# Vision-transformer block on one core: the last batch's exponential scores in two PSUM buffers, in an order of their own

## The chip, the cores and the metric

One NeuronCore of a Trainium2 chip runs the whole kernel in one launch. The metric is the device time of one execution in microseconds (us). The kernel before was run three times: 481.43, 482.00 and 482.85 us, median 482.0 us.

## What is computed

The input x has 16 batches of 256 x 64 complex numbers. A state-space kernel generation turns it into h, 16 batches x 256 tokens x 256 features. Then come attention with 16 heads over 4 key/value heads of width 16, and a feed-forward network with squared ReLU and a routed part that is taken only where a gate is one:

```python
dA = (1.0 + dtA / 2) / (1.0 - dtA / 2)
h = 2.0 * jnp.einsum('chn,hnl->chl', C * B[None], jnp.exp(jnp.log(dA)[:, :, None] * jnp.arange(L))).real
q, k, v = projections of _layernorm(h), rotary tables on q and k
probs = jax.nn.softmax(einsum('bthd,bshd->btsh', q, k) * scale, axis=2)
h = h + (einsum('btsh,bshd->bthd', probs, v) @ Wo.T + bo)
x2 = _layernorm(h)
out = h + _sq_relu(x2 @ Ws1) @ Ws2 + out_routed      # out_routed: top-2 gates, truncated
```

## The kernel before

All engine programs are written by hand, with semaphores between them; each engine runs its instructions in the order written. A first stage (some 100 us) generates h in `h_feat`. After it the 16 batches (b = 0 to 15, `CH` = 16) go through a software pipeline of steps: in step s, attention of batch s (exponentials and weighted values) runs beside the row maxima of batch s+1, the projections and rope of batches s+2 and s+3, and the closing chain of batch s-1 ("post"). Attention of a batch has 8 units (u), each of two heads. The parts that matter here, with the PE line of each in the profile:

- `max_scores(b, u)` (L488) writes scores of a unit into `max_ps`, two PSUM banks; DVE (VectorE) takes the row maximum of each bank (`row_max`, L1310). The 16 maxima of a batch are split into bf16 parts on POOL, transposed on PE (fill "mt", L558), copied on ACT (L842) and placed by one DMA of SP's queue (`place_max`, L336, region<-max_t) as three more rows of the query stack.
- `exp_scores(b, u)` (L504) writes the scores, with the maximum already subtracted through those rows, into `exp_ps`, two other PSUM banks; ACT (ScalarE) takes the exponential of all 1024 columns (`exponentials`, L851) into `probs`, and counts `exp_done`. `exp_scores(b, 0)` waits for the placed maxima; unit u waits for the exponentials of unit u-1, since all units share `exp_ps`.
- `values(b, g)` (L521) multiplies two units' probabilities by the values into `ctx_ps`; ACT copies `ctx_ps` to `ctx_raw` after g = 1 and g = 3 (`take_ctx`, L859).
- The closing chain of a batch: t4a/t4b (transposes, L565), division by the sums on DVE (L1334, L1337), t5 (transposes, L469), ACT copy (L832), wo0/wo1 (L574), addition and statistics on DVE (L1321, L1293), t6 (transposes, L469), ACT copy (L836), up (L583), ACT ReLU (L839), DVE square (L1369), down (L588), DVE addition (L1326) and the store to `out`.
- These fills share three PSUM banks (`misc`) in turn. `bank_table` derives the turn from the order of `AHEAD` and of `FILLS` in each step; a fill waits until the one three places before it in that table has been taken.

The order around the change: PE, ACT and DVE run `step(s)` for s = 1 to 15 (`STEPS[:-1]`), then `last_batch()`. Step 15 has no maxima, projections or "mt" left to do: it holds the 8 exponential units of batch 15 and the closing chain of batch 14 in the places where every step has them. `last_batch` then runs the closing chain of batch 15, cut into halves of 128 tokens (lines L605, L612, L618, L623, L628 on PE; L938, L943, L948, L953 on ACT; L1475, L1484, L1491 on DVE), with `busy` (L453), transposes of the identity that nothing reads, ahead of and behind t4 of batch 15. Last come the choice of gates (`choose`, L1399 to L1406, on DVE: one call for batches 0 to 14 and one for batch 15), the check whether any token is routed, and the last two stores.

```python
after(pe, exp_done, UNITS * b + u)          # exp_scores: its buffer must have been read
```

Of the kernel before, what the change touches and what calls it, by code (L numbers as in the profile page):

```python
# [65 lines left out]
STEPS = range(1, CH + 1)  # L66
# [4 lines left out]
         ("qkv1", 3), ("mt", 1))  # L71

# [5 lines left out]
def bank_table():  # L78

    order = list(AHEAD) + [(name, s + SHIFT[name]) for s in STEPS for name in FILLS if is_batch(s + SHIFT[name])]  # L80
    return {f: (i % MISC, order[i - MISC] if i >= MISC else None) for i, f in enumerate(order)}
# [12 lines left out]
def vit_block_kernel(nc, xh, log_dt, pole, wqkv, bqkv, wo, bo, ws1, ws2, w1, w2, wr,  # L94
                     cos_t, sin_t, ident_d, out):
    with ExitStack() as ctx:
# [175 lines left out]

        def bank(name, b):
            return misc[bank_of[name, b][0]]
# [3 lines left out]
        def _(sp):  # L278
# [87 lines left out]
            for s in STEPS:  # L366
                step(s)
# [22 lines left out]
        def _(pe):  # L390
# [102 lines left out]
            def exp_scores(b, u):  # L493

                if not is_batch(b):
                    return
                if u == 0:
                    pe.wait_ge(max_row[b % 2], 16 * (b // 2 + 1))
                if (b, u) == (0, 0):
                    pe.wait_ge(max_red, 2 * (UNITS + 2))  # L500
                after(pe, exp_done, UNITS * b + u)
                for n, j, i in heads_of(u):
                    for t in range(TT):
                        last = pe.matmul(exp_ps[:, i, SEQ * t:SEQ * (t + 1)],  # L504
                                         k_stack[b % STACKS][0:KROWS, j, P * t:P * (t + 1)],
                                         q_stack[b % STACKS][0:KROWS, n, :], start=True, stop=True)
                last.then_inc(exp_mm, 1)
# [84 lines left out]
            def last_batch():  # L592
# [3 lines left out]
                pe.wait_ge(max_red, 2 * UNITS * CH)  # L596
                values(b, 3)
                busy(max_ps[:, 0], 5)
                fill("t4a", b)
                fill("t4b", b)  # L600
                busy(max_ps[:, 1], 2)
# [6 lines left out]
                for t in range(TT):  # L608
                    pe.wait_ge(taken[f"t4{'ab'[t]}"], b + 1)
                    pe.wait_ge(last_ct, t + 1)  # L610
                    for k in range(2):
                        ins = pe.matmul(bank(f"wo{t}", b)[:, 0:DL], ctx_t[:, k, halves(t)], wo_sb[:, k, :],  # L612
                                        start=(k == 0), stop=(k == 1))
                    ins.then_inc(filled[f"wo{t}"], 1)
                for t in range(TT):
# [15 lines left out]
            def step(s):  # L631
# [29 lines left out]
                exp_scores(s, 6)  # L661
                values(s, 2)
                fill("mt", near)
                max_scores(late, 0)
# [48 lines left out]
            for s in STEPS[:-1]:  # L713
                step(s)
# [30 lines left out]
        def _(act):  # L745
# [98 lines left out]
            def exponentials(b, u):  # L844
# [6 lines left out]
                act.activation(probs[g % 2][:, 2 * half:2 * half + 2, :], exp_ps[:], ACT.Exp, scale=SCALE) \  # L851
# [102 lines left out]

            for s in STEPS[:-1]:
                step(s)
# [14 lines left out]
        def _(pool):  # L971
# [39 lines left out]
            def inverse_std2(b):  # L1011
# [3 lines left out]
                pool.wait_ge(ag2, 2 * b + 2)  # L1015
                pool.tensor_tensor(var_eps[1][:], mean_var[1][b % 2][:, :, 1], eps_tile[:], ALU.add).then_inc(ve2, 1)  # L1016
# [100 lines left out]
            for s in STEPS:  # L1117
                step(s)
# [3 lines left out]
        def _(dve):  # L1122
# [342 lines left out]
            def last_batch():  # L1465

                b = CH - 1
                halves = lambda t: slice(P * t, P * (t + 1))
                take("t4a", b)
                take("t4b", b)  # L1470
                dve.wait_ge(ag2, 2 * b)
# [9 lines left out]
                dve.wait_ge(filled["down"], b)  # L1481
# [4 lines left out]
                choose(b, CH)  # L1486
# [7 lines left out]
            for s in STEPS[:-1]:  # L1494
                step(s)
            choose(0, CH - 1)
# [80 lines left out]
```

## Time and profile before

| | |
|---|---|
| three runs | 481.43, 482.00, 482.85 us; median 482.0 |
| the profiled execution | 481.79 us |
| its span (first to last instruction) | 479.4 us |
| mean granted TensorE clock | 0.988 |
| busy: PE, DVE, ACT, POOL | 428.9, 379.8, 286.1, 220.4 us |

The span is the stretch between the first and the last instruction that the profiler saw, and 2.4 us shorter than the execution's own time. An engine's busy time says how full it was; which of them set the end is told by the chain of work that ended last. A timeline row gives the start and the duration of a run of like instructions, and in brackets how long the engine had been idle and on whom it waited.

### The profile page before, as it was taken

How to read it: one execution, taken by the hardware profiler on the slowest of the kernel's cores; microseconds unless marked ns; L12 is line 12 of the kernel's file. 1: busy time of each engine (PE TensorE's matmuls, PEld its weight loads, DVE VectorE, ACT ScalarE, POOL GpSimd, SP SyncE). 2: the span in 40 equal slices, each digit the busy share in tenths (PEclk: the TensorE clock that was granted, in tenths of full speed). 3: DMA queues.
4: the chain of work that ended last, by engine and by line, in shares of the span. 5: the costliest groups of instructions: out<-in, count | busy, mean ns of one | idle time of the engine just before them, and what ended most of it. 6: DMA issues, size and time to landing. Idle time of an engine off the chain costs nothing.

```text
span 479.4 us, 10224 instructions
## 1 busy us (share of the span) xinstructions
PE 428.9 (89%) x3545; PEld 309.2 (65%) x3545; DVE 379.8 (79%) x829; ACT 286.1 (60%) x447; POOL 220.4 (46%) x404
## 2 busy tenths in 40 slices
PE   0759888997788999999999999999999999999875
PEld 0458888884653767666676766667676666656443
DVE  6999999967795878778787878878787877867245
ACT  1289888871235757656575756566575666565651
POOL 4014455525747274564547356554736556311011
PEclk9959999999999999999999999999999999999999
DMA  6990000003840314143322404332240423320011
GB/s 195 249 188 6 0 0 0 0 1 53 113 86 2 72 58 96 42 101 63 91 67 64 104 26 105 64 93 57 73 106 25 106 61 95 65 65 23 25 45 44
DMA packets 33516, 32.71 MB, mean 68 GB/s; under 512 B 4736, under 2 KB 30784, under 8 KB 33216
## 3 DMA queue, kind: packets, MB, share of 16 engines
q1 hardware_dynamic: 33024, 31.81, 27.9%
q10 hardware_dynamic: 448, 0.33, 0.7%
q8 instruction: 26, 0.43, 0.4%
q14 instruction: 18, 0.15, 0.1%
HBM read 5.87 MB, written 8.39 MB: 30 GB/s over the span
## 4 chain that ended last, share of the span: by engine, by line
PE 64%; DVE 20%; issue 5%; ACT 4%; DMA 3%; DVEq 1%; SPq 1%; POOL 0%; POOLq 0%
PE rest_ps L521 12%; PE exp_ps L504 11%; PE max_ps L488 10%; PE rest_ps L542 7%; PE rest_ps L574 6%; DVE region L1262 6%; DVE neg_max L1310 4%; DVE region L1254 4%; PE rest_ps L583 3%; PE rest_ps L469 3%; PE rest_ps L588 3%; PE rest_ps L565 2%; PE rest_ps L548 1%; ACT arena L851 1%; DMA k_stack<-arena 1%
## 5 line engine op out<-in xcount | busy, mean ns | idle before, releaser
L1310 DVE TENSOR_REDUCE neg_max<-max_ps 128x2 f32<-128x512 f32 x246 | 157.1, 681 | 28.5 <-PE max_ps L488 28.5
L851 ACT ACTIVATE arena<-exp_ps 128x1024 f32<-128x1024 f32 x128 | 131.4, 1026 | 79.7 <-PE exp_ps L504 79.5
L504 PE MATMUL exp_ps<-region,k_stack 99*128 99x256 bf16 x512 | 77.3, 273 | 2.2 <-ACT arena L851 1.4
L488 PE MATMUL max_ps<-k_stack,region 96*128 96x256 bf16 x492 | 75.5, 273 | 3.4 <-DMA k_stack<-arena 1.6
L521 PE MATMUL rest_ps<-arena,tokens 128*17 128x256 f32 x1024 | 67.7, 382 | 2.3 <-ACT arena L851 2.3
L992 POOL TENSOR_TENSOR region<-region 128x448 f32<-128x448 f32 x32 | 35.8, 1140 | 57.1 <-DVE region L1254 57.1
L488 PEld LDWEIGHTS max_ps<-k_stack,region 96*128 96x128 bf16 x492 | 44.1, 98 | 24.2 <-DVE neg_max L1310 5.6
L504 PEld LDWEIGHTS exp_ps<-region,k_stack 99*128 99x128 bf16 x512 | 47.0, 97 | 18.9 <-issue 4.2
L542 PE MATMUL rest_ps<-wqkv_sb,h_feat 128*128 128x392 f32 x128 | 46.9, 494 | 0.2 <-DVE tokens L1345 0.2
L1059 POOL TENSOR_TENSOR arena<-arena 128x512 bf16<-128x512 f32 x15 | 17.3, 1156 | 56.8 <-ACT arena L879 56.8
L521 PEld LDWEIGHTS rest_ps<-arena,tokens 128*17 128x17 f32 x1024 | 23.5, 96 | 28.5 <-issue 14.1
L1254 DVE TENSOR_TENSOR region<-arena 128x896 f32 (+1 forms) x32 | 38.0, 1225 | 2.3 <-issue 2.2
L1016 POOL TENSOR_TENSOR var_eps<-mean_var,eps_tile 128x2 f32<-128x2 f32 x16 | 3.1, 196 | 73.2 <-DVE mean_var L1298 59.6
L1041 POOL TENSOR_TENSOR arena<-tokens,cos_sb 128x320 f32<-128x320 f32 x30 | 24.4, 813 | 24.9 <-DVE tokens L1345 19.1
L400 PE MATMUL max_ps<-region 128*128 128x128 f32 x256 | 30.6, 278 | 4.0 <-DVE region L1262 3.3
L400 PE MATMUL exp_ps<-region 128*128 128x128 f32 x256 | 30.7, 278 | 3.2 <-DVE region L1262 3.2
L574 PE MATMUL rest_ps<-wo_sb,arena 128*128 128x264 f32 x120 | 33.2, 399 | 0.0
L859 ACT COPY arena<-rest_ps 128x512 f32<-128x512 f32 x31 | 18.2, 586 | 24.6 <-PE rest_ps L521 24.6
L400 PEld LDWEIGHTS max_ps<-region 128*128 128x128 f32 x256 | 29.2, 192 | 5.6 <-issue 4.3
L400 PEld LDWEIGHTS exp_ps<-region 128*128 128x128 f32 x256 | 29.2, 192 | 4.7 <-issue 3.7
L542 PEld LDWEIGHTS rest_ps<-wqkv_sb,h_feat 128*128 128x128 f32 x128 | 22.0, 190 | 10.9 <-DVE tokens L1345 0.4
L1262 DVE TENSOR_TENSOR region<-h_all,rest_ps 128x768 f32 (+1 forms) x32 | 28.9, 943 | 0.1
(198 smaller groups left out, 728.2 us busy)
## 6 DMA issues: line engine op xcount, KB each, us to landing
region<-arena SPq DMA_DIRECT2D x94, 128.0 KB, 3.4
x_keep<-arena SPq DMA_DIRECT2D x16, 256.0 KB, 2.3
out<-h_all SPq DMA_DIRECT2D x15, 256.0 KB, 2.1
k_stack<-arena SPq DMA_DIRECT2D x94, 32.0 KB, 3.0
h_all<-in_xh SPq DMA_DIRECT2D x1, 2048.0 KB, 13.4
h_all<-in_xh SPq DMA_DIRECT2D x2, 1024.0 KB, 20.3
arena<-region SPq DMA_DIRECT2D x2, 512.0 KB, 10.4
arena<-h_feat SPq DMA_DIRECT2D x1, 448.0 KB, 7.0
```

The costliest lines, as they stand in the source:

```text
L400: last = pe.matmul(banks[:, h, :], r1[:, h, :], l[:, h, :], start=(n == 0), stop=(n == 1))
L488: last = pe.matmul(dst[:, i, SEQ * t:SEQ * (t + 1)], q_stack[b % STACKS][0:STACK, n, P * t:P * (t + 1)], k_stack[b % STACKS][0:STACK, j, : ...
L504: last = pe.matmul(exp_ps[:, i, SEQ * t:SEQ * (t + 1)], k_stack[b % STACKS][0:KROWS, j, P * t:P * (t + 1)], q_stack[b % STACKS][0:KROWS, n ...
L521: last = pe.matmul(ctx_ps[COL * j:COL * j + VW, SEQ * (g % 2):SEQ * (g % 2 + 1)], tokens[:, b % TOKENS, t, QK_HEADS + j, :], probs[g % 2][ ...
L542: last = pe.matmul(dst[:, 0:QKV + NE], h_feat[:, b, t, k, :], wqkv_sb[:, k, :], start=(k == 0), stop=(k == 1))
L574: last = pe.matmul(dst[:, 0:DL], ctx_t[:, k, P * t:P * (t + 1)], wo_sb[:, k, :], start=(k == 0), stop=(k == 1))
L851: act.activation(probs[g % 2][:, 2 * half:2 * half + 2, :], exp_ps[:], ACT.Exp, scale=SCALE) \
L992: pool.tensor_tensor(r1[:, part], r1[:, part], r2[:, part], ALU.add).then_inc(summed, 1)
L1041: pool.tensor_tensor(rc, heads, table(cos_sb, 0, HD), ALU.mult).then_inc(rope_m, 1)
L1254: dve.tensor_tensor(prod[half][r].rearrange("p (h i j) -> p h i j", h=n, i=8)[:, :, 1:8, :], xs, ys, ALU.mult).then_inc(multiplied, 1)
L1262: dve.tensor_tensor(prod[half][2 + r].rearrange("p (h c a) -> p h c a", h=n, c=CH)[:, :, :, 1:A_N], xs, ys, ALU.mult).then_inc(multiplied, 1)
L1310: dve.tensor_reduce(neg_max[b % 2][:, :, i, g, c], src[:, i, :].rearrange("p (t k) -> p t k", t=TT), AX.X, ALU.max, negate=True).then_inc( ...
```

## The change

It has four parts.

1. Step 15 leaves `step` and is written out in `last_batch`, in an order of its own. In batch 15 the odd units of `exp_scores` write to `max_ps` (free since the last maxima), the even ones to `exp_ps`, and unit u > 0 waits for the exponentials of unit u-2 only. All 8 units and `values(15, 0..3)` go ahead of t6, up and down of batch 14; up of batch 14 now comes behind t4a/t4b of batch 15, and down of batch 14 between wo0/wo1 and t6 of batch 15. ACT and DVE follow in the same order; SP's queue keeps its order.
2. `STEPS` ends at step 14 and the table `TAIL` gives the turn of the `misc` banks for the rest. wo0/wo1 of batch 15 get the bank wait written out, POOL gets a wait for its own earlier result.
3. In step 13 the first maxima of batch 15, `max_scores(15, 0)`, come ahead of `values(13, 2)` and "mt" of batch 14 instead of behind them (in step 14 the same move finds no work).
4. Both `busy` calls of `last_batch` (7 transposes) go, and `choose` covers batches 0 to 13 first and 14 to 15 last instead of 0 to 14 and 15.

```diff
+        def exp_bank(b, u):
+            return max_ps if b == CH - 1 and u % 2 else exp_ps
...
-                after(pe, exp_done, UNITS * b + u)
+                after(pe, exp_done, UNITS * b + u - int(b == CH - 1 and u > 0))
...
-                values(b, 3)
-                busy(max_ps[:, 0], 5)
+                values(b - 1, 3)
+                exp_scores(b, 0)
+                exp_scores(b, 1)
+                fill("t4a", b - 1)
+                fill("t4b", b - 1)
+                exp_scores(b, 2)
+                exp_scores(b, 3)
+                values(b, 0)
+                exp_scores(b, 4)
+                fill("t5", b - 1)
+                exp_scores(b, 5)
+                values(b, 1)
+                exp_scores(b, 6)
+                fill("wo0", b - 1)
+                exp_scores(b, 7)
+                fill("wo1", b - 1)
+                values(b, 2)
+                values(b, 3)
+                fill("t6", b - 1)
                 fill("t4a", b)
                 fill("t4b", b)
-                busy(max_ps[:, 1], 2)
+                fill("up", b - 1)
...
+                fill("down", b - 1)
...
                 exp_scores(s, 6)
+                if s >= CH - 3:
+                    max_scores(late, 0)
                 values(s, 2)
                 fill("mt", near)
-                max_scores(late, 0)
+                if s < CH - 3:
+                    max_scores(late, 0)
...
+                take_ctx(b - 1, 1)
+                for u in range(4):
+                    exponentials(b, u)
+                exponentials(b, 4)
+                take("t5", b - 1)
+                exponentials(b, 5)
+                take_ctx(b, 0)
+                exponentials(b, 6)
+                exponentials(b, 7)
                 act.wait_ge(pv_mm, 4 * b + 4)
...
+                take("t6", b - 1)
+                take("up", b - 1)
...
+                take("t4a", b - 1)
+                take("t4b", b - 1)
+                choose(0, b - 1)
+                take("wo0", b - 1)
+                take("wo1", b - 1)
+                statistics(b - 1, 1, ("wo0", "wo1"), st2, ag2)
                 take("t4a", b)
                 take("t4b", b)
+                square(b - 1)
...
-                dve.wait_ge(filled["down"], b)
+                take("down", b - 1)
...
-                choose(b, CH)
+                choose(b - 1, CH)
```

The first place is PE in step 15, from the first exponential scores of batch 15. L565 is t4 and L469 t5 of batch 14. Before:

```order
L504 MATMUL exp_ps<-region,k_stack 128x256 x4
L565 MATMUL rest_ps<-ident,arena 128x128 x8
L504 MATMUL exp_ps<-region,k_stack 128x256 x4
L469 MATMUL rest_ps<-ident,ctx_n 128x128 x4
L504 MATMUL exp_ps<-region,k_stack 128x256 x4
L521 MATMUL rest_ps<-arena,tokens 17x256 x8
L574 MATMUL rest_ps<-wo_sb,arena 128x264 x2
L504 MATMUL exp_ps<-region,k_stack 128x256 x4
L574 MATMUL rest_ps<-wo_sb,arena 128x264 x2
L469 MATMUL rest_ps<-ident,h_all 128x128 x4
L504 MATMUL exp_ps<-region,k_stack 128x256 x4
L521 MATMUL rest_ps<-arena,tokens 17x256 x8
```

With the change (L513 is `exp_scores`, L574 t4, L530 `values`, L477 t5, L583 wo):

```order
L513 MATMUL exp_ps<-region,k_stack 128x256 x4
L513 MATMUL max_ps<-region,k_stack 128x256 x4
L574 MATMUL rest_ps<-ident,arena 128x128 x8
L513 MATMUL exp_ps<-region,k_stack 128x256 x4
L513 MATMUL max_ps<-region,k_stack 128x256 x4
L530 MATMUL rest_ps<-arena,tokens 17x256 x8
L513 MATMUL exp_ps<-region,k_stack 128x256 x4
L477 MATMUL rest_ps<-ident,ctx_n 128x128 x4
L513 MATMUL max_ps<-region,k_stack 128x256 x4
L530 MATMUL rest_ps<-arena,tokens 17x256 x8
L513 MATMUL exp_ps<-region,k_stack 128x256 x4
L583 MATMUL rest_ps<-wo_sb,arena 128x264 x2
```

Every second unit now has another buffer, and t5 and wo of batch 14 stand after more units than before.

The second place is PE after that, up to the tail of batch 15. Before (L583 is up and L588 down of batch 14, L453 is `busy`, L565 t4 of batch 15):

```order
L583 MATMUL rest_ps<-arena,ws_sb 128x256 x2
L504 MATMUL exp_ps<-region,k_stack 128x256 x4
L588 MATMUL rest_ps<-ws_sb,hid 128x256 x2
L504 MATMUL exp_ps<-region,k_stack 128x256 x4
L521 MATMUL rest_ps<-arena,tokens 17x256 x8
L504 MATMUL exp_ps<-region,k_stack 128x256 x4
L521 MATMUL rest_ps<-arena,tokens 17x256 x8
L453 MATMUL max_ps<-ident 128x128 x5
L565 MATMUL rest_ps<-ident,arena 128x128 x8
L453 MATMUL max_ps<-ident 128x128 x2
L605 MATMUL max_ps<-ident,ctx_n 128x128 x4
L612 MATMUL rest_ps<-wo_sb,arena 128x264 x4
```

With the change (L477 is t6, L592 up, L597 down of batch 14; L631, L640, L647 are the lines of batch 15's chain that were L605, L612, L618):

```order
L513 MATMUL max_ps<-region,k_stack 128x256 x4
L583 MATMUL rest_ps<-wo_sb,arena 128x264 x2
L530 MATMUL rest_ps<-arena,tokens 17x256 x16
L477 MATMUL rest_ps<-ident,h_all 128x128 x4
L574 MATMUL rest_ps<-ident,arena 128x128 x8
L592 MATMUL rest_ps<-arena,ws_sb 128x256 x2
L631 MATMUL max_ps<-ident,ctx_n 128x128 x4
L640 MATMUL rest_ps<-wo_sb,arena 128x264 x4
L597 MATMUL rest_ps<-ws_sb,hid 128x256 x2
L647 MATMUL exp_ps<-ident,h_all 128x128 x4
```

Up and down of batch 14 moved from between the exponential units into batch 15's chain, and the two runs of L453 are gone.

The third place is PE at the end of step 13, where L488 is `max_scores(15, 0)` and L558 "mt" of batch 14. Before:

```order
L504 MATMUL exp_ps<-region,k_stack 128x256 x4
L521 MATMUL rest_ps<-arena,tokens 17x256 x8
L558 MATMUL rest_ps<-ident_b,max_parts 48x128 x2
L488 MATMUL max_ps<-k_stack,region 128x256 x4
L504 MATMUL exp_ps<-region,k_stack 128x256 x4
```

With the change:

```order
L513 MATMUL exp_ps<-region,k_stack 128x256 x4
L496 MATMUL max_ps<-k_stack,region 128x256 x4
L530 MATMUL rest_ps<-arena,tokens 17x256 x8
L567 MATMUL rest_ps<-ident_b,max_parts 48x128 x2
L513 MATMUL exp_ps<-region,k_stack 128x256 x4
```

The maxima's scores now stand ahead of the weighted values and of "mt".

## Rows read from the trace of the kernel before

**Rows 1.** The page, part 4: shares by engine of the chain that ended last
```profile
PE 64%; DVE 20%; issue 5%; ACT 4%; DMA 3%; DVEq 1%; SPq 1%; POOL 0%; POOLq 0%
```

**Rows 2.** Windows: length; busy PE, PEld, DVE, ACT, POOL; granted clock, DMA share, GB/s
```profile
446.57:464.80 18.23, 14.49 (x128) 8.70 (x129) 6.66 (x21) 10.66 (x13) 1.26 (x4) 1.00 0.09 31
464.80:479.40 14.60, 9.05 (x61) 6.05 (x61) 6.44 (x27) 2.93 (x9) 1.38 (x4) 0.96 0.10 37
```

**Rows 3.** Timeline of last step, PE and ACT: start, us, engine, line, xcount, idle before
```profile
448.12 0.61 PE L504 MATMUL exp_ps<-region,k_stack 99*128 99x256 bf16 x4 [0.49 <-DMA region<-max_t]
...
448.76 1.02 ACT L851 ACTIVATE arena<-exp_ps 128x1024 f32<-128x1024 f32 x1 [0.48 <-PE exp_ps L504]
...
449.84 0.61 PE L504 MATMUL exp_ps<-region,k_stack 99*128 99x256 bf16 x4 [0.24 <-ACT arena L851]
...
452.11 1.06 PE L521 MATMUL rest_ps<-arena,tokens 128*17 128x256 f32 x16
...
453.10 1.16 PE L574 MATMUL rest_ps<-wo_sb,arena 128*128 128x264 f32 x4
...
454.09 0.60 PE L504 MATMUL exp_ps<-region,k_stack 99*128 99x256 bf16 x4
...
454.53 1.06 PE L574 MATMUL rest_ps<-wo_sb,arena 128*128 128x264 f32 x4
```

**Rows 4.** The same timeline, batch 14's own chain inside the last step
```profile
456.87 0.59 ACT L836 COPY arena<-rest_ps 128x512 f32<-128x512 f32 x1 [1.11 <-PE rest_ps L469]
...
458.19 1.13 PE L583 MATMUL rest_ps<-arena,ws_sb 128*128 128x256 f32 x4
...
459.36 0.38 ACT L839 ACTIVATE hid_relu<-rest_ps 128x256 f32<-128x256 f32 x1 [0.44 <-PE rest_ps L583]
459.77 0.43 DVE L1369 TENSOR_TENSOR hid<-hid_relu 128x256 f32<-128x256 f32 x1 [2.47 <-ACT hid_relu L839]
...
460.34 1.10 PE L588 MATMUL rest_ps<-ws_sb,hid 128*128 128x256 f32 x4 [0.59 <-DVE hid L1369]
...
461.48 0.88 DVE L1326 SCALAR_TENSOR_TENSOR h_all<-rest_ps,inv,h_all 128x256 f32<-128x256 f32 x2 [1.29 <-PE rest_ps L588]
```

**Rows 5.** The same timeline, batch 15's tail
```profile
464.81 1.06 PE L521 MATMUL rest_ps<-arena,tokens 128*17 128x256 f32 x16 [1.21 <-ACT arena L851]
...
466.45 1.06 PE L565 MATMUL rest_ps<-ident,arena 128*128 128x128 f32 x8
...
467.94 0.44 PE L605 MATMUL max_ps<-ident,ctx_n 128*128 128x128 f32 x2 [0.21 <-DVE ctx_n L1337]
...
468.99 2.02 PE L612 MATMUL rest_ps<-wo_sb,arena 128*128 128x264 f32 x8
...
470.85 0.38 PE L618 MATMUL exp_ps<-ident,h_all 128*128 128x128 f32 x2
...
473.18 0.28 ACT L953 ACTIVATE hid_relu<-max_ps 128x128 f32<-128x128 f32 x1 [0.33 <-PE max_ps L623]
```

**Rows 6.** The same timeline, first instruction of both choose calls on DVE
```profile
462.27 0.40 DVE L1399 TENSOR_REDUCE arena<-h_all 128x30 f32<-128x240 f32 x1
...
473.70 0.16 DVE L1399 TENSOR_REDUCE arena<-h_all 128x2 f32<-128x16 f32 x1
```

**Rows 7.** Timeline from step 13 into step 14
```profile
423.43 0.61 PE L504 MATMUL exp_ps<-region,k_stack 99*128 99x256 bf16 x4
...
423.97 1.06 PE L521 MATMUL rest_ps<-arena,tokens 128*17 128x256 f32 x16
...
424.95 0.29 PE L558 MATMUL rest_ps<-ident_b,max_parts 128*48 128x128 bf16 x2
```

**Rows 8.** The chain of waits, in order of time: start, us, what
```profile
425.68 2.75 DMA region<-max_t
```

**Rows 9.** Windows, early generation stage, columns as in rows 2
```profile
24.00:28.00 4.00, 0.00 (x0) 0.00 (x0) 3.89 (x10) 3.93 (x4) 0.00 (x0) 0.52 1.03 182
```

**Rows 10.** Timeline of PE after that window
```profile
28.75 6.24 PE L440 MATMUL max_ps<-ident 128*128 128x128 f32 x30 [6.85 <-DVEq L1236]
```

More of the change, by code:

```diff
@@ L65 @@
 SHIFT = dict(t4a=-1, t4b=-1, qa=2, ka=2, t5=-1, wo0=-1, wo1=-1, t6=-1, t1=3, up=-1, qkv0=3, down=-1, mt=1, qkv1=3)
-STEPS = range(1, CH + 1)
+STEPS = range(1, CH - 1)
 AHEAD = (("t1", 0), ("t1", 1), ("t1", 2), ("qkv0", 0), ("qkv1", 0), ("qkv0", 1), ("qkv1", 1), ("qa", 0), ("ka", 0),
@@ L71 @@
          ("qkv1", 3), ("mt", 1))
+TAIL = (("t4a", CH - 2), ("t4b", CH - 2), ("t5", CH - 2), ("wo0", CH - 2), ("wo1", CH - 2), ("t6", CH - 2),
+        ("t4a", CH - 1), ("t4b", CH - 1), ("up", CH - 2), ("wo0", CH - 1), ("wo1", CH - 1), ("down", CH - 2))
 def is_batch(b):
@@ L78, in bank_table @@
 def bank_table():
-    order = list(AHEAD) + [(name, s + SHIFT[name]) for s in STEPS for name in FILLS if is_batch(s + SHIFT[name])]
+    order = list(AHEAD) + [(name, s + SHIFT[name]) for s in STEPS for name in FILLS if is_batch(s + SHIFT[name])] \
+        + list(TAIL)
     return {f: (i % MISC, order[i - MISC] if i >= MISC else None) for i, f in enumerate(order)}
@@ L365, in _ @@
             place_max(1)
-            for s in STEPS:
+            for s in range(1, CH + 1):
                 step(s)
@@ L500, in exp_scores @@
                     pe.wait_ge(max_red, 2 * (UNITS + 2))
-                after(pe, exp_done, UNITS * b + u)
+                after(pe, exp_done, UNITS * b + u - int(b == CH - 1 and u > 0))
+                dst = exp_bank(b, u)
                 for n, j, i in heads_of(u):
                     for t in range(TT):
-                        last = pe.matmul(exp_ps[:, i, SEQ * t:SEQ * (t + 1)],
+                        last = pe.matmul(dst[:, i, SEQ * t:SEQ * (t + 1)],
                                          k_stack[b % STACKS][0:KROWS, j, P * t:P * (t + 1)],
@@ L610, in last_batch @@
                     pe.wait_ge(last_ct, t + 1)
+                    other = bank_of[f"wo{t}", b][1]
+                    pe.wait_ge(taken[other[0]], other[1] + 1)
                     for k in range(2):
@@ L712, in _ @@
             exp_scores(0, 7)
-            for s in STEPS[:-1]:
+            for s in STEPS:
                 step(s)
@@ L850, in exponentials @@
                     after(act, pv_mm, 4 * b + g - 1)
-                act.activation(probs[g % 2][:, 2 * half:2 * half + 2, :], exp_ps[:], ACT.Exp, scale=SCALE) \
+                act.activation(probs[g % 2][:, 2 * half:2 * half + 2, :], exp_bank(b, u)[:], ACT.Exp, scale=SCALE) \
                     .then_inc(exp_done, 1)
@@ L953, in last_batch @@
                     act.activation(hid_relu[:, halves(t)], max_ps[:, t, D:D + P], ACT.Relu).then_inc(last_relu, 1)
-            for s in STEPS[:-1]:
+            for s in STEPS:
                 step(s)
@@ L1015, in inverse_std2 @@
                 pool.wait_ge(ag2, 2 * b + 2)
+                after(pool, rs2, 2 * b)
                 pool.tensor_tensor(var_eps[1][:], mean_var[1][b % 2][:, :, 1], eps_tile[:], ALU.add).then_inc(ve2, 1)
@@ L1116, in _ @@
                 rope(3, t)
-            for s in STEPS:
+            for s in range(1, CH + 1):
                 step(s)
@@ L1492, in last_batch @@
                                              op0=ALU.mult, op1=ALU.add).then_inc(last_out, 1)
-            for s in STEPS[:-1]:
+            for s in STEPS:
                 step(s)
-            choose(0, CH - 1)
             last_batch()
```

## The prediction, as it was put on record

> **What bounds the kernel now.** Times are in us. I read first the chain that ended last [rows 1]: PE holds 64% of it, DVE 20%, ACT 4%. So TensorE is the engine to follow. But that is a mean over the whole kernel, and the change touches only its end, so next come the windows [rows 2]. The step that begins at 446.57 takes 18.23 with PE busy 14.49 and ACT 10.66; the tail behind it takes 14.60 with PE busy 9.05. Neither stretch is full on any engine: there is waiting to be won, and the timeline tells where.
>
> In the last step [rows 3] the reader should see a ring of two. `exp_scores` starts on PE at 448.12, the exponential on ACT at 448.76 lasts 1.02, and only then, at 449.84, may PE write the next unit: one unit takes 1.72 although PE needs 0.44 of it (454.09 to the next instruction at 454.53). Between the units stand pieces of batch 14's closing chain, each waiting for another engine. The step ends for batch 15 with `values(15, 3)` at 464.81 [rows 5], 16.69 after its first `exp_scores`. Behind it comes a tail in which each engine hands one half-batch to the next.
>
> **Part 1: the order of the last step.** With two buffers a unit waits only for the unit two before it, and most of batch 14's chain is out of the way. I add up what PE issues between 448.12 and the new `values(15, 3)`. By its starts in rows 3 a unit of scores takes 0.44, `values` 0.99 (452.11 to 453.10), the first wo 0.99. A fp32 or bf16 group's row is 0.16 longer than the time after which the next starts (0.60 against 0.44), so wo1 is 1.06 - 0.16 = 0.90, t4a with t4b 0.90 (1.06 in [rows 5]), and t5, half as many transposes, 0.45. Sum: 8 x 0.44 + 3 x 0.99 + 0.99 + 0.90 + 0.90 + 0.45 = 9.73.
>
> One wait stays inside. Unit 3 needs the exponential of unit 1. ACT takes unit 0 from 448.76 to 449.78 and unit 1 to 450.80, so unit 3 may start at 450.86 where PE would be ready at 448.12 + 0.88 + 0.90 + 0.44 = 450.34: 0.52. Later waits find their exponential done: unit 4 needs unit 2 (done at 451.82), and PE comes to it after `values(15, 0)` at 452.3; the others have more room. So `values(15, 3)` starts at 448.12 + 9.73 + 0.52 = 458.37. ACT's own sum stays below: 8 x 1.02 and two copies of 0.59 [rows 4] from 448.76 end at 458.10, and `values(15, 3)` needs the last exponential. The two bounds lie 0.2 apart, so the step is now about equally full on both. Against 464.81 this gives **-6.44**. The choice for batches 0 to 13 now runs on DVE inside this step, where DVE is busy 6.66 of 18.23 [rows 2]; seven instructions of at most 0.4 [rows 6] between the divisions of t4 and wo0 of batch 14 are hidden there. Were that cover gone, they would cost some 2.5.
>
> **Part 2: what was moved behind it.** Batch 14's t6, up and down and their copies now lie in batch 15's tail. Moved by -6.44, t4 of batch 15 (466.45, [rows 5]) starts at 460.01; t6 fits between `values` and it, since PE waits there for ACT's copy anyway (464.81 + 0.99 against 466.45, a hole of 0.65 that `busy` partly filled; t6 needs 0.45). Up (1.13 - 0.16 = 0.97, [rows 4]) starts at 460.91 and ends at 461.88, while the first half of L605 would be ready at 467.94 - 6.44 = 461.50: 0.38 late. The ReLU of up starts 1.17 after up (458.19 to 459.36), at 462.08, lasts 0.38, and is queued on ACT ahead of the copies that wo waits for, so the first copy is ready 0.43 later than its shifted time; the second half is hardly touched. I take 0.34 for wo (L612, 468.99). Down stands between wo and L618 (470.85): PE is in order, so its 0.97 adds in full. Together L618 is **+1.31** late against its shifted time. The second half is less late (0.85 by the same sum), but the first half's copy, up and ReLU precede it on every engine, so I let 1.31 stand. DVE's addition for down (0.88) falls where DVE waits for the ReLU of batch 15, between L618 and 473.18, and is hidden; so are the square (0.43) behind the divisions of t4, and t6's copy of 0.59 behind those of `ctx_ps`, since up could not start before 460.91 anyway.
>
> `choose` takes 4 tiles at the end where it took 2. Its first instruction is 0.16 at width 16 and 0.40 at width 240 [rows 6], so 16 more columns are 0.02, for four wide instructions 0.07. The 7 `busy` transposes gone win at most the 0.1 by which they held t4 up; I book nothing.
>
> **Part 3: step 13.** `max_scores(15, 0)`, 0.44 of PE time, comes ahead of `values(13, 2)` (423.97) and "mt" (424.95) [rows 7]. No wait of PE shows in these rows, so "mt", ACT's copy and the DMA that places the maxima all start 0.44 later. That DMA is on the chain with 2.75 [rows 8]; step 14's first `exp_scores` waits for its landing. DVE gets its first maxima of batch 15 earlier, but then waits for PE's next scores, which stand behind step 14's first exponential unit. From there the step runs in order on PE. I find no row where 0.44 would be caught up: **+0.44**. Bounds: 0, if a later wait absorbs it, and 0.6, a whole row of such scores.
>
> POOL's new wait is for its own instruction of a step before, the wo waits for t4 of batch 15 taken long ago: nothing. SP's queue keeps its order; the store of batch 14 is issued some 5 later than before, still ahead of the last stores.
>
> **Sum**: -6.44 + 1.31 + 0.07 + 0.44 = -4.62. Against the profiled execution, 481.79, this is 477.2 (span 474.8). That execution is 0.2 below the median of the three runs, 482.0. About 0.3% (1.4) is what a measurement of this kernel can tell from no change.
>
> **Rivals.**
>
> *A, the tail gives back all of it.* Each engine's share of batch 14's moved chain adds serially to batch 15's: copy 0.59, up 0.97, ReLU 0.38, square 0.43, down 0.97, addition 0.88 [rows 4], 4.22 instead of 1.31: 480.1. For it speaks that a tail of handovers has no slack to hide in; against it that three of the six sit on an engine that waits at that time. Chance 0.13.
>
> *B, step 13 costs nothing*, or its earlier maxima are worth as much as the later DMA: 476.7. For it: DVE's maxima did wait for PE there. Against: the chain goes through the DMA. Chance 0.13.
>
> *C, the second buffer brings no overlap*, so the change does not do what it says: units still take 1.72 each, 13.8 in all, and with 1.0 for a `values` that PE can't fit between them the step is 1.9 shorter; parts 2 and 3 take 1.8 of it: 481.7. Against it: in rows 3 no other wait than that for ACT is seen. Chance 0.04.
>
> *D, slower: TensorE's clock falls.* The 7 transposes kept PE busy just ahead of the tail. The trace shows the granted clock at 1.00 in the last step and 0.96 over the tail [rows 2], and at 0.52 in a window in which PE did nothing for 4 [rows 9]; at that lower level, 1.2 GHz, 30 transposes took 6.24 [rows 10] or 0.21 each, at 2.4 GHz 8 take 1.06. So all PE work doubles. From `values(15, 3)` to the end PE's own part of the chain is 1.0 + 0.9 + 0.4 + 2.0 + 0.4 [rows 5], up with some 1.0 and down with some 0.2 behind the last square, and the moved 1.9, some 7.8: 477.2 + 7.8 = 485.0. It decides from 4.6 of chained PE work at the lower level on. Against it: the fullest stretch now comes right ahead of the tail, and the longest hole of PE that I add is under 1. Chance 0.04.
>
> The Trainium skill, "TensorE: Matmul & The Clock Gate", section "Part 1: The HAM clock gate", says that "the default state is throttled, and activity releases the throttle"; by that rule taking out filler work speaks against this change, and D is what it would make of it. The trace agrees with the rule in its early stage [rows 9, 10]; that the clock would fall in this tail no row shows.
>
> **How the numbers follow.** My forecast has 0.66, A 0.13, B 0.13, C 0.04, D 0.04. The predicted time is the forecast's, 477.2. Below, the range takes in B (476.7), the bound of t4 and of ACT's overlapping exponentials and the spread of the runs: 475.9. Above it reaches to A, 480.1. C and D stay out. Faster by over 0.3% (below 480.6) are the forecast, A and B: 0.92; C is within it, 0.04; D slower, 0.04.
>
> **What would show it.** In the profile after: `values(15, 3)` some 10.2 behind the first `exp_scores` of batch 15, exponentials on ACT nearly back to back in between; from that `values` to the last instruction 15.9 to 16.0 where it was 14.6; up and down of batch 14 as the rows that L605 and L618 stand behind; and step 14's first `exp_scores` waiting some 0.4 longer for its DMA (the 0.49 at 448.12, one step later, should stay). The prediction is wrong if PE still waits for ACT at each unit, if the tail grows by more than 2, or if the granted clock of the last 25 falls below 1.00 while PE still has work.

## The result, and the profile after

| | median, us | runs | ratio to the kernel before, 95% interval |
|---|---|---|---|
| before | 481.79 | 4 (481.43 to 482.85) | |
| changed | 477.85 | 4 (476.57 to 478.51) | 0.9897 [0.9873, 0.9921] |
| changed, again on another chip | 478.14 | 5 (477.55 to 479.74) | 0.9903 [0.9879, 0.9928] |

The change makes the kernel about 1% faster. (The two medians of the first rows alone divide to 0.9918, which lies within the interval of 0.9897.) The profiled execution of the changed kernel took 476.57 us, with a span of 474.1. That is the shortest of its four runs, 1.3 us below their median, so stretches inside the trace are compared below rather than whole times.

The page of the changed kernel, part 4, where rows 1 stood:

```profile
PE 65%; DVE 20%; issue 5%; ACT 4%; DMA 3%; DVEq 1%; SPq 1%; POOL 0%; POOLq 0%; ACTq 0%
```

The shares are as before. Its windows (columns as in rows 2): the last step from the first `exp_scores` of batch 15 to its `values(15, 3)`, then the tail in three pieces.

```profile
448.42:458.69 10.27, 9.99 (x104) 6.70 (x108) 4.45 (x14) 8.84 (x11) 0.00 (x0) 1.00 0.01 2
458.69:466.00 7.31, 7.10 (x55) 5.35 (x48) 4.19 (x16) 2.08 (x6) 1.25 (x4) 1.00 0.11 38
466.00:471.00 5.00, 2.59 (x15) 1.67 (x13) 3.87 (x19) 1.43 (x5) 1.25 (x4) 1.00 0.29 105
471.00:474.10 3.10, 0.19 (x2) 0.09 (x2) 0.45 (x3) 0.00 (x0) 0.00 (x0) 0.57 0.24 85
```

The reader should see that PE is busy 9.99 of 10.27 in the step, where it was 14.49 of 18.23 with its head [rows 2], and 7.10 of the next 7.31. TensorE's granted clock is 1.00 up to 471.00; it is lower only in the last piece, in which PE has one small product left to do.

The timeline of the step (L513 is `exp_scores`, L883 the exponential, L530 `values`):

```profile
448.42 0.61 PE L513 MATMUL exp_ps<-region,k_stack 99*128 99x256 bf16 x4 [0.34 <-DMA region<-max_t]
...
448.87 0.60 PE L513 MATMUL max_ps<-region,k_stack 99*128 99x256 bf16 x4
449.06 1.02 ACT L883 ACTIVATE arena<-exp_ps 128x1024 f32<-128x1024 f32 x1 [0.34 <-PE exp_ps L513]
...
449.99 1.02 ACT L883 ACTIVATE arena<-max_ps 128x1024 f32<-128x1024 f32 x1
...
450.89 1.03 ACT L883 ACTIVATE arena<-exp_ps 128x1024 f32<-128x1024 f32 x1
...
451.06 0.61 PE L513 MATMUL max_ps<-region,k_stack 99*128 99x256 bf16 x4 [0.28 <-ACT arena L883]
...
457.76 1.92 PE L530 MATMUL rest_ps<-arena,tokens 128*17 128x256 f32 x32
```

Against [rows 3], unit 1 follows unit 0 on PE by 0.45 instead of 1.72, and ACT's exponentials start 0.93 and 0.90 apart, less than the 1.02 that each row lasts. The only wait for ACT left stands ahead of unit 3: the row at 451.06 gives 0.28, counted from the end of unit 2's row. The last row holds `values(15, 2)` and `values(15, 3)`; the chain of waits gives both 1.85 together, so the second starts some 0.93 after the first, at 458.69. That is 10.27 after 448.42, against 16.69 before. ACT ends its last exponential at 458.00, 0.69 earlier, so PE sets the length of this step.

The tail (L574 is t4 of batch 15, L592 up and L871 the ReLU of batch 14, L631 t5, L640 wo, L597 down of batch 14, L647 t6 of batch 15, L1542 the last addition, L754 the product that decides on routing):

```profile
460.26 1.06 PE L574 MATMUL rest_ps<-ident,arena 128*128 128x128 f32 x8
...
461.17 1.03 PE L592 MATMUL rest_ps<-arena,ws_sb 128*128 128x256 f32 x4
...
462.03 0.73 PE L631 MATMUL max_ps<-ident,ctx_n 128*128 128x128 f32 x4
462.23 0.38 ACT L871 ACTIVATE hid_relu<-rest_ps 128x256 f32<-128x256 f32 x1 [1.34 <-PE rest_ps L592]
...
462.98 2.02 PE L640 MATMUL rest_ps<-wo_sb,arena 128*128 128x264 f32 x8 [0.21 <-issue]
...
464.83 1.03 PE L597 MATMUL rest_ps<-ws_sb,hid 128*128 128x256 f32 x4
...
465.70 0.60 PE L647 MATMUL exp_ps<-ident,h_all 128*128 128x128 f32 x4
...
469.71 0.88 DVE L1542 SCALAR_TENSOR_TENSOR h_all<-exp_ps,inv,h_all 128x256 f32<-128x256 f32 x2
...
471.39 0.19 PE L754 MATMUL rest_ps<-any_gate 128*1 128x1 f32 x2 [2.18 <-DVE any_gate L1554]
```

From `values(15, 3)` to L640 it is 4.29, against 4.18 before [rows 5]; to L647 7.01 against 6.04 for L618; to the last product (476.68 in the kernel before) 12.70 against 11.87. Down itself takes 0.87, from 464.83 to 465.70. The chain of waits of the changed kernel (start, us, what) shows which half sets the end behind it:

```profile
457.83 1.85 PE rest_ps L530 x32
...
466.19 0.38 ACT arena L991
...
466.62 1.17 PE max_ps L652 x8
...
467.81 0.28 ACT hid_relu L996
```

The first half's copy at 466.19 is now followed by both halves of up in one go, and the ReLU of the second half starts at 467.81, 2.11 after L647. Before it was 2.33 after L618 (470.85 to 473.18, [rows 5]), since there the second half of t6 had to wait for DVE.

Last, the end of step 13 and the start of step 14 (L496 is `max_scores(15, 0)`, L567 "mt"), where rows 7 and 8 stood:

```profile
423.37 0.61 PE L513 MATMUL exp_ps<-region,k_stack 99*128 99x256 bf16 x4
...
423.82 0.60 PE L496 MATMUL max_ps<-k_stack,region 96*128 96x256 bf16 x4
...
425.34 0.29 PE L567 MATMUL rest_ps<-ident_b,max_parts 128*48 128x128 bf16 x2
...
428.82 0.61 PE L513 MATMUL exp_ps<-region,k_stack 99*128 99x256 bf16 x4 [0.48 <-DMA region<-max_t]
```

```profile
426.06 2.72 DMA region<-max_t
```

"mt" comes 1.97 after the sixth exponential unit of batch 13 (unit 6, counted from 0), against 1.52; the DMA takes its 2.72; and step 14 starts 5.45 after that unit. In the kernel before it started at 428.47, 5.04 after.

### The profile page after: what moved, and what is told of

Its sections match the earlier page's. It is cut to its first block, busy times and chain, and to the rows that moved or that the text cites. A ratio compares the mean times of both kernels' runs of the same rounds, so it can differ in the third digit from the quotient of the medians.

```text
span 474.1 us, 10212 instructions
## 1 busy us (share of the span) xinstructions
PE 426.3 (90%) x3538; PEld 309.0 (65%) x3538; DVE 379.3 (80%) x829; ACT 285.0 (60%) x447; POOL 219.8 (46%) x404
## 4 chain that ended last, share of the span: by engine, by line
PE 65%; DVE 20%; issue 5%; ACT 4%; DMA 3%; DVEq 1%; SPq 1%; POOL 0%; POOLq 0%; ACTq 0%
PE rest_ps L530 13%; PE exp_ps L513 11%; PE max_ps L496 10%; PE rest_ps L551 7%; PE rest_ps L583 6%; DVE region L1306 6%; DVE region L1298 4%; DVE neg_max L1354 4%; PE rest_ps L477 3%; PE rest_ps L592 3%; PE rest_ps L597 3%; PE rest_ps L574 3%; PE rest_ps L557 1%; DMA k_stack<-arena 1%; PE rest_ps L546 1%
## 5 line engine op out<-in xcount | busy, mean ns | idle before, releaser
L883 ACT ACTIVATE arena<-exp_ps 128x1024 f32<-128x1024 f32 x124 | 127.3, 1027 | 75.7 <-PE exp_ps L513 75.6
L496 PE MATMUL max_ps<-k_stack,region 96*128 96x256 bf16 x492 | 75.3, 273 | 2.9 <-DMA k_stack<-arena 1.5
L513 PE MATMUL exp_ps<-region,k_stack 99*128 99x256 bf16 x496 | 74.9, 273 | 1.9 <-ACT arena L883 0.9
L530 PE MATMUL rest_ps<-arena,tokens 128*17 128x256 f32 x1024 | 67.5, 382 | 1.9 <-ACT arena L883 1.9
L496 PEld LDWEIGHTS max_ps<-k_stack,region 96*128 96x128 bf16 x492 | 44.4, 98 | 23.1 <-issue 5.1
L513 PEld LDWEIGHTS exp_ps<-region,k_stack 99*128 99x128 bf16 x496 | 45.3, 97 | 18.1 <-issue 5.1
L530 PEld LDWEIGHTS rest_ps<-arena,tokens 128*17 128x17 f32 x1024 | 23.6, 96 | 28.2 <-issue 14.2
L583 PE MATMUL rest_ps<-wo_sb,arena 128*128 128x264 f32 x120 | 33.1, 398 | 0.0
## 6 DMA issues: line engine op xcount, KB each, us to landing
h_all<-in_xh SPq DMA_DIRECT2D x1, 2048.0 KB, 14.4
```

Of the source, the lines that this page charges most:

```text
L496: last = pe.matmul(dst[:, i, SEQ * t:SEQ * (t + 1)], q_stack[b % STACKS][0:STACK, n, P * t:P * (t + 1)], k_stack[b % STACKS][0:STACK, j, : ...
L513: last = pe.matmul(dst[:, i, SEQ * t:SEQ * (t + 1)], k_stack[b % STACKS][0:KROWS, j, P * t:P * (t + 1)], q_stack[b % STACKS][0:KROWS, n, : ...
L530: last = pe.matmul(ctx_ps[COL * j:COL * j + VW, SEQ * (g % 2):SEQ * (g % 2 + 1)], tokens[:, b % TOKENS, t, QK_HEADS + j, :], probs[g % 2][ ...
L583: last = pe.matmul(dst[:, 0:DL], ctx_t[:, k, P * t:P * (t + 1)], wo_sb[:, k, :], start=(k == 0), stop=(k == 1))
```

## Experiments

The whole times of one kernel spread over 1 to 4 us. The last experiment shows that the profiled executions part from each other in the first 140 us, far ahead of the change. So each kernel is also compared over one stretch of its trace, from the sixth exponential unit of batch 13 (423.43 before, [rows 7]) to the product that decides on routing. All in us. The ratios are against the kernel before on the same chip, whose medians were 482.79 and 482.63 us on the chips of the lower rows, so a median is not to be held against the 481.79 of the first row. The third column is the difference to the changed kernel's stretch.

| kernel | stretch | difference | median | ratio, 95% interval |
|---|---|---|---|---|
| before | 53.25 | +5.23 | 481.79 | |
| changed | 48.02 | | 477.85 | 0.9897 [0.9873, 0.9921] |
| changed again | 48.09 | +0.07 | 478.14 | 0.9903 [0.9879, 0.9928] |
| step 13 as it was | 47.61 | -0.41 | 476.46 | 0.9874 [0.9848, 0.9900] |
| one buffer, new order | 52.14 | +4.12 | 481.93 | 0.9983 [0.9966, 1.0001] |
| two buffers, old order | 52.60 | +4.58 | 481.71 | 0.9983 [0.9965, 1.0000] |
| down twice | 48.91 | +0.89 | 478.61 | 0.9911 [0.9889, 0.9933] |
| down between the halves | 47.79 | -0.23 | 476.14 | 0.9870 [0.9853, 0.9887] |
| both, down between and step 13 | 47.29 | -0.73 | 476.50 | 0.9884 [0.9863, 0.9905] |
| `busy` put back | 48.69 | +0.67 | 478.43 | 0.9916 [0.9896, 0.9936] |

### The changed kernel again

> The changed kernel once more, as the partner of the other kernels of this group. Theory (the sum of the prediction, with the sizes its trace showed: last step -6.4, start of it +0.3, tail +0.8): 5.3 us less span than the kernel before, granted clock at 1.00 until the last instruction of TensorE. Rival (the clock): its runs spread more than those of the kernel before because the clock falls inside the tail in some of them; a profile with a longer span would then show a granted clock below 1.00 while TensorE still has work in the last 25 us.

The stretch came out the same to 0.07, and the granted clock is 1.00 from the first `exp_scores` of batch 15 (450.47) to the last product (473.44). The whole profiled execution was 2.1 us longer all the same: its sixth exponential unit of batch 13 stood at 425.35, 2.0 later than in the first trace. What makes these two executions differ lies ahead of the change. The rival, a clock that falls inside the tail, is out for this execution; where the 2.0 come from is told in the last experiment.

### Step 13 in its old order

```diff
-                if s >= CH - 3:
-                    max_scores(late, 0)
                 values(s, 2)
                 fill("mt", near)
-                if s < CH - 3:
-                    max_scores(late, 0)
+                max_scores(late, 0)
```

> The changed kernel with max_scores(15, 0) back behind values(13, 2) and mt. Theory (0.44 of TensorE time stood ahead of the DMA that the next step waits for): 0.3 to 0.4 us less than the changed kernel, the first exponential scores of batch 14 start 4.90 to 4.95 us after mt's predecessor exactly as before (5.04 from exp unit 6 of batch 13 to exp unit 0 of batch 14, against 5.45 now). Rival (step 13 costs nothing, something else holds the start): within 0.1 us of the changed kernel. Rival (earlier maxima help): up to 0.5 us more.

Its timeline, the same places:

```profile
423.99 0.61 PE L513 MATMUL exp_ps<-region,k_stack 99*128 99x256 bf16 x4
...
425.52 0.29 PE L567 MATMUL rest_ps<-ident_b,max_parts 128*48 128x128 bf16 x2
...
429.02 0.61 PE L513 MATMUL exp_ps<-region,k_stack 99*128 99x256 bf16 x4
```

"mt" is back at 1.53 after the unit, and step 14 starts 5.03 after it, as before the change (5.04). The stretch is 0.41 shorter than with the move. So this part of the change costs 0.4 us, and the earlier maxima buy nothing: DVE has them sooner, but its next wait for PE, at the start of step 14, is 1.97 in the changed kernel and 1.17 here.

### One buffer in the new order

```diff
-            return max_ps if b == CH - 1 and u % 2 else exp_ps
+            return exp_ps
...
-                after(pe, exp_done, UNITS * b + u - int(b == CH - 1 and u > 0))
+                after(pe, exp_done, UNITS * b + u)
```

> The changed kernel's new order with all units of batch 15 in exp_ps again, unit u waiting for unit u-1. Theory (the ring of 1.72 us per unit hides every piece of TensorE work between units, none being over 1.0): from the first exp_scores to values(15, 3) 8 x 1.72 = 13.8 us against 10.27 in the changed kernel and 16.69 before; whole kernel 3.6 us more than the changed one, 1.7 less than before. Rival (the order does nearly all of it, buffers are a detail): under 1 us more than the changed kernel. Rival (the buffers do nearly all of it): 6 us more.

Timeline: units 0, 1 and 7, then the two `values`.

```profile
448.18 0.61 PE L513 MATMUL exp_ps<-region,k_stack 99*128 99x256 bf16 x4 [0.32 <-DMA region<-max_t]
...
449.90 0.61 PE L513 MATMUL exp_ps<-region,k_stack 99*128 99x256 bf16 x4 [1.12 <-ACT arena L883]
...
460.26 0.61 PE L513 MATMUL exp_ps<-region,k_stack 99*128 99x256 bf16 x4 [0.22 <-ACT arena L883]
...
461.69 1.92 PE L530 MATMUL rest_ps<-arena,tokens 128*17 128x256 f32 x32
```

Seven periods take 12.08, 1.73 each: the ring has the period that [rows 3] show (1.72), and everything between units hides in it. I had forgotten the end: wo1 and `values(15, 2)` stand behind unit 7 and take 1.9, more than unit 7's own exponential. So the step takes 14.4 (461.69 + 0.93 - 448.18), not 13.8, and the kernel 4.1 more than the changed one, not 3.6. Both rivals are out.

### Two buffers in the old order

```diff
+                if (b, u) == (CH - 1, 1):
+                    pe.wait_ge(max_red, 2 * UNITS * CH)
-                after(pe, exp_done, UNITS * b + u)
+                after(pe, exp_done, UNITS * b + u - int(b == CH - 1 and u > 0))
+                dst = exp_bank(b, u)
```

with `exp_bank` and ACT's reading as in the change; all else is the kernel before.

> The kernel before with the two buffers for batch 15 alone, its order of the last step and its tail unchanged. Theory (batch 14's chain of handovers, walked through TensorE's order, sets the step by itself): from the first exp_scores to values(15, 3) 15.6 us against 16.69, whole kernel 1.0 us less than before. Rival (the buffers do nearly all of it): 4 to 6 us less than before.

Its timeline, and below it one row of the kernel before (L469 is t6 there, L472 here):

```profile
450.24 0.61 PE L510 MATMUL exp_ps<-region,k_stack 99*128 99x256 bf16 x4 [0.49 <-DMA region<-max_t]
...
457.90 0.63 PE L472 MATMUL rest_ps<-ident,h_all 128*128 128x128 f32 x4 [0.62 <-DVE h_all L1327]
...
462.04 1.10 PE L594 MATMUL rest_ps<-ws_sb,hid 128*128 128x256 f32 x4 [0.58 <-DVE hid L1375]
...
466.31 1.06 PE L527 MATMUL rest_ps<-arena,tokens 128*17 128x256 f32 x16 [1.21 <-ACT arena L857]
```

```profile
456.20 0.63 PE L469 MATMUL rest_ps<-ident,h_all 128*128 128x128 f32 x4 [0.62 <-DVE h_all L1321]
```

The step takes 16.07, against 16.69: the second buffer alone is worth 0.6 (expected 1.1). PE waits for DVE ahead of t6 (0.62 at 457.90) and of down (0.58 at 462.04), and `values(15, 3)` waits 1.21 for the last exponential. All three waits stand in the kernel before in the same size: 0.62 at 456.20, 0.59 at 460.34 [rows 4], 1.21 at 464.81 [rows 5]. From wo0 to down both kernels take 7.24. So the ring of 1.72 was not what paced most of the old step: of the seven periods between its units three are 1.72 or 1.73, the other four 2.13 to 2.58, and those are set by batch 14's pieces and their handovers. The second buffer takes away only the ring's part, 0.42 ahead of wo0 and 0.20 behind down, and there the wait for DVE ahead of t5 grows from 0.24 to 0.64. Taken with the run before, the four corners of the step are 16.7 (neither), 16.1 (buffers), 14.4 (order) and 10.3 (both). Singly the parts save 0.6 and 2.3, together 6.4: either part alone leaves the other's limit standing.

### Down of batch 14 issued twice

```diff
-                    for t in range(TT):
+                    for t in (0, 1, 0, 1) if b == CH - 2 else range(TT):
```

> The changed kernel with the matmuls of down for batch 14 issued twice (same result, four instead of two). Theory (down stands in full on TensorE's path between wo and the transposes of t6 of batch 15): the second copy adds its whole 0.87 us to the stretch from the last values to the end, 15.4 to 16.3 us. Rival (part of it falls into a wait that is there anyway): under 0.5 us more.

```profile
465.84 1.89 PE L597 MATMUL rest_ps<-ws_sb,hid 128*128 128x256 f32 x8
...
467.56 0.60 PE L647 MATMUL exp_ps<-ident,h_all 128*128 128x128 f32 x4
```

Down now holds PE for 1.72 instead of 0.87, and the stretch is 0.89 longer. It stands on the path in full, as forecast. (The 15.4 in what was expected is counted from `values(15, 3)`.)

### Down between the halves of t6

```diff
-                fill("down", b - 1)
                 for t in range(TT):
+                    if t == 1:
+                        fill("down", b - 1)
                     pe.wait_ge(taken[f"wo{t}"], b + 1)
```

> The changed kernel with down of batch 14 placed between the two halves of t6 of batch 15. Theory (of the 0.87 us only the first half of the chain sees all; ScalarE's copy of the first half now runs beside down): 0.3 to 0.4 us less than the changed kernel, since up of the second half starts at its own copy. Rival (the second half sets the end and sees down in full either way): within 0.1 us.

```profile
464.72 0.38 PE L648 MATMUL exp_ps<-ident,h_all 128*128 128x128 f32 x2
...
464.94 1.03 PE L597 MATMUL rest_ps<-ws_sb,hid 128*128 128x256 f32 x4
...
465.80 0.38 PE L648 MATMUL exp_ps<-ident,h_all 128*128 128x128 f32 x2
...
466.02 1.34 PE L653 MATMUL max_ps<-arena,ws_sb 128*128 128x128 f32 x8
...
466.22 0.37 ACT L992 COPY arena<-exp_ps 128x256 f32<-128x256 f32 x1 [0.64 <-PE exp_ps L648]
```

Up of batch 15 (L653) starts 0.22 behind the second half of t6, its operands of the first half copied already during down. The gain in the stretch is 0.23, 0.29 if both are counted from `values(15, 2)`; what was expected, 0.3 to 0.4, is missed by a little. ACT's second copy only starts at 466.22, and up's second half needs it; that this is where the missing 0.1 went is not shown.

### Both at once

> Both at once: down between the halves of t6 and step 13 in its old order. Theory (the two gains lie in different stretches and add): 0.43 + 0.35 = 0.8 us less than the changed kernel in the stretch from the sixth exponential unit of batch 13 to the end, 49.9 to 50.0 us against 50.7 in the changed kernel and 56.0 in the one before; some 6.0 us less than the kernel before. Rival (one gain is lost to the other): 0.4 us less than the changed kernel.

The stretch is 0.73 shorter than in the changed kernel, and 5.96 shorter than in the kernel before; to the end of the span it is 50.06 against 55.97. The two gains add: 0.41 and 0.23 singly, 0.64, where 0.8 had been expected. Over whole executions this version can't be told from either part of it: 0.9884 [0.9863, 0.9905], and 0.9868 [0.9840, 0.9896] when it was run again (475.72 us median of 5). Its medians, 476.50 and 475.72, lie below those of the kernel before and of the changed kernel.

### The transposes put back

> The changed kernel with the 5 and 2 transposes of the identity put back around t4 of batch 15. Theory (the clock does not fall here with or without them, and there is no hole left for them): 0.4 to 0.6 us more than the changed kernel, granted clock 1.00 up to the last matmuls as without them. Rival (they keep the clock up in some runs): less spread, and a median no higher than the changed kernel's.

Timeline and windows (L461 is `busy`):

```profile
460.11 0.71 PE L461 MATMUL max_ps<-ident 128*128 128x128 f32 x5
```

```profile
457.76:466.00 8.24, 7.89 (x71) 6.21 (x71) 4.31 (x14) 2.31 (x7) 1.25 (x4) 1.00 0.10 34
466.00:472.17 6.17, 3.36 (x21) 2.24 (x19) 4.68 (x22) 1.43 (x5) 1.25 (x4) 1.00 0.30 107
```

They cost 0.67, about their own time and a little over the 0.4 to 0.6 expected, and the granted clock is 1.00 in either piece, as it is without them. The spread of its six runs (477.15 to 479.87) is no narrower. Taking them out was worth what they last, once the hole that they filled was gone.

### Where executions differ: transfers in the first 40 us, and a clock that falls at 122 us

In four of the eleven profiled executions of these kernels without additional filler the granted clock falls in windows between 120 and 132 us, long ahead of the change. The strongest case is the kernel with two buffers in the old order (windows, and timeline of PE; L456 are four filler transposes):

```profile
124.00:128.00 4.00, 3.44 (x17) 2.61 (x16) 1.65 (x3) 0.09 (x1) 3.84 (x8) 0.50 1.14 129
...
132.00:136.00 4.00, 4.00 (x38) 3.82 (x37) 3.86 (x7) 0.85 (x2) 0.00 (x0) 1.00 0.16 41
```

```profile
120.35 0.63 PE L554 MATMUL rest_ps<-ident,rope_sum 128*128 128x128 f32 x4 [1.72 <-POOL rope_sum L1057]
...
121.98 0.64 PE L559 MATMUL rest_ps<-ident,rope_sum 128*64 128x128 f32 x2 [1.00 <-DVE tokens L1351]
...
126.12 1.06 PE L456 MATMUL rest_ps<-ident 128*128 128x128 f32 x4
...
132.16 0.60 PE L456 MATMUL rest_ps<-ident 128*128 128x128 f32 x4
```

Four transposes take 1.06 at the clock of 0.50 (1.2 GHz) and 0.60 at 1.00 (2.4 GHz). Ahead of the fall PE waited 1.72 for POOL's rope, then 1.00 for DVE. The same two waits stand in the seven executions whose clock stayed at 1.00, so the holes alone do not decide it. I filled them with transposes, in the best version (both at once, above) and in the changed kernel:

```diff
-            busy(max_ps[:, 0], 16)
+            busy(max_ps[:, 0], 28)
             fill("qa", 1)
+            busy(max_ps[:, 0], 6)
             fill("ka", 1)
-            busy(max_ps[:, 0], 10)
+            busy(max_ps[:, 0], 20)
```

> The best version so far (down between the halves, step 13 in its old order) with the holes of TensorE between 118 and 125 us filled by transposes that nothing reads: 28 instead of 16, 6 more between the two fills of batch 1's rope, 20 instead of 10. Theory (in some executions the clock falls behind these holes, 1.06 us for four transposes in place of 0.60, and that makes most of the spread of 1 to 3 us between executions of one kernel): granted clock 1.00 in every window from 116 to 140, runs within 1 us of each other, median 0.5 to 1.5 us under the same kernel without them. Rival (the spread comes from the loads of the first 40 us): same spread and same median, or up to 0.5 us more where the transposes run over the holes.

> The changed kernel with the same added transposes alone. Theory: as for e8, median 0.5 to 1.5 us under the changed kernel's 478 us, and a narrower spread. Rival: same spread and median.

> The best version so far once more (same kernel as e6), as the partner of e8 on the same chip. Expected: the stretch from the sixth exponential unit of batch 13 to the any-gate product 47.3 us as in e6, runs spread over 2 to 3 us, and where its profiled execution is long, a granted clock below 1.00 between 120 and 140 us.

In both profiles with filler the two waits shrink to 0.42 and 0.35 or less, and the clock is 1.00 in every window from 112 to 140. But so it was in the partner without filler, and the times did not follow: 476.49 (475.79 to 478.09) with filler against 475.72 (475.58 to 477.20) without, and 477.98 (476.60 to 478.84) for the changed kernel. The gain of 0.5 to 1.5 us that was expected is not there.

The traces say why. Where the clock fell, PE's filler transposes took longer, but mostly inside its next wait, for the DMA into `k_stack`: that wait is 0.23 to 0.56 in the four executions with a fall and 1.32 to 1.57 in the seven without. Counted from PE's first filler group behind the generation (at 103.4 in most traces) to the sixth exponential unit of batch 13, the trace of the two-buffer kernel above, where the low clock lasted to 131, is 2.3 us longer than those without a fall; the other three with one are at most 0.2 longer.

The 2.0 us by which the second trace of the changed kernel was longer stood there before: its first filler group started at 105.25 instead of 103.42, 1.83 late. They go back to a DMA transfer issued near 23.7, for which the copy L790 on ACT waits. In the second trace the chain of waits runs through it, in the first it does not. The copy in the first trace and in the second:

```profile
35.77 0.30 ACT L790 COPY region<-arena 64x128 f32<-64x128 f32 x1 [1.77 <-DMA arena<-region]
```

```profile
37.62 0.30 ACT L790 COPY region<-arena 64x128 f32<-64x128 f32 x1 [2.49 <-DMA arena<-region]
```

In the kernel with down twice this copy starts at 36.74 and the filler group at 104.37, in the best version with filler at 37.30 and 104.92. The trace with step 13 as it was is 0.7 late from an earlier transfer on (filler group at 104.16). In all others the copy starts at 35.77 or earlier and the filler group at 103.4. So in four of the five long traces it is a transfer of the first 40 us, which was the rival in what was expected, and in one it is the clock. Executions without a profile show both, too: of the 23 of the kernel before on one chip the four with the lowest mean clock (0.975 to 0.977) took 483.5 to 483.9, over their median of 482.8, and three longer ones (484.0 to 484.8) had a clock of 0.979 to 0.985. No run changes those transfers, so what a kernel would gain there stays open, as does how often the clock falls.

## Why the prediction was right, and where its sizes were off

The time, 477.85, was forecast as 477.2, in the range 475.9 to 480.1, and the forecast's mechanism is the one seen. Step by step:

- **The last step, -6.44: held.** From the first `exp_scores` to `values(15, 3)` it is 10.27 against 10.25 in the sum. That it fits so closely is in part luck, as two small errors cancel inside. ACT's exponentials start 0.90 apart, not 1.02, so the wait ahead of unit 3, counted as the prediction counts it, from 0.44 behind the start of unit 2 (450.18), was 0.44 instead of 0.52; PE's pieces took 9.83 in all instead of 9.73. One reading was too simple: the prediction says that one unit takes 1.72 and, against rival C, that no other wait than that for ACT is seen. In four of the seven periods it was batch 14's chain that paced the old step. The sum by PE's pieces does not use that reading, and the two kernels with one part each show that it needs both parts; the prediction does not say so.
- **The tail, +1.31 and 0.07 for the choice: too high, 0.83 in all.** The term failed in three places. For wo I took 0.34, measured 0.11: the first half of t5 was 0.21 late, not 0.38, and the second followed it without a hole (one row of four at 462.03), where PE had waited for DVE between the halves before. Down was taken at 0.97, measured 0.87. And I let the first half's lateness stand for the end, though my own sum had the second half less late; the stretch from t6 to the last ReLU became 0.22 shorter. From that ReLU on 0.08 was added (3.58 to the last product, against 3.50 before), as forecast. Down on the path in full was right, as its doubling showed. From `values(15, 3)` to the last instruction it is 15.41, where the prediction looked for 15.9 to 16.0.
- **Step 13, +0.44: held.** 0.41 at the start of step 14, and 0.41 back when it was undone. From there to the start of the last step it is 19.60 against 19.65; the wait for the DMA there became 0.34 and did not stay at 0.49, as the prediction had it.
- **The sum, -4.62: 0.6 short of the trace.** The stretch shrank by 5.23 and the span by 5.3, the difference being nearly all the tail's. The medians of all runs show less, -3.9, and the ratio 0.9897 some 5.0; its interval reaches from 3.8 to 6.1 and takes in all three.
- **Rivals.** A, the tail gives all back (4.22), is out: 0.83. B, step 13 for nothing, is out. C, no overlap, is out by ACT's starts. D, the clock in the tail, is out: it was at 1.00 up to 471.00, and putting the transposes back cost their time and brought no clock. The 0.96 over the old tail [rows 2] had been no warning: there too it was 1.00 from 464.81 to the last product at 476.68, and lower only behind it. The rule of the Trainium skill, "TensorE: Matmul & The Clock Gate", section "Part 1: The HAM clock gate", that "activity releases the throttle", is borne out elsewhere in this kernel: in the two-buffer kernel the clock came back to 1.00 behind its fall while PE was busy 4.00 of 4.00 us (128 to 132). In this tail, with PE busy 7.10 of 7.31, the clock did not fall, with the transposes or without.

## What to carry to other kernels

When a buffer's ring paces a stage and other work stands between its uses, count both ways out before building one: here the second buffer alone gave 0.6 us, the order alone 2.3, the two 6.4, because the old order was held by handovers that no buffer removes, and the new order by the ring. Work taken from a full step into a latency-bound tail costs less than its duration where it meets a wait (up, 0.86 on PE, made the next piece 0.21 late), and its full duration where it stands between two links of the chain on one in-order engine (down, 0.87); placing it between two halves returned 0.23. And a step moved ahead of the instruction that feeds a DMA delays that DMA by all of its time (here 0.4), even where the engine that it was to help is idle.

## What the runs showed of the hardware that I had not expected

ACT's exponentials of 1024 columns last 1.02 to 1.04 in the trace (units 0 to 3), but with scores and buffer ready they start 0.90 to 0.93 apart, so durations summed give too long a bound. And the clock fell to 0.50 behind holes of 1.7 and 1.0 us that are split by short work (from 122 to 131 us in the strongest case), in some executions of the same program and not in others. That was worth 2.3 us in one trace and at most 0.2 in three, where the slower work ran inside a wait that was there anyway. A DMA transfer of the first 40 us that landed up to 1.9 later explains more of the long traces.
